# A quantised activation turned by a DMA transpose instead of by TensorE

**Profile.** One profiled execution on the slowest core, in us unless ns is written; L12 is line 12 of the kernel. 1 busy time (PEld: TensorE's weight loads), 2 busy tenths in 40 slices (PEclk: granted clock), 3 DMA queues, 4 the chain that ended last, 5 costly groups with the idle time before them and its releaser, 6 DMA issues.

```text
span 112.0 us, 2778 instructions
## 1 busy us (share of the span) xinstructions
PE 100.5 (90%) x824; PEld 71.6 (64%) x824; DVE 97.5 (87%) x277; ACT 83.7 (75%) x113; POOL 49.0 (44%) x55
## 2 busy tenths in 40 slices
PE   0878994678999999999999999999999997999990
PEld 0423761346776777777777777787868685767860
DVE  5369789999889999898989898989898989999781
ACT  4028579188898897979797888888797979799810
POOL 6568767244524352616171717171616162534300
PEclk9999999999999999999999999999999999999999
DMA  1998355764402631353135305430202020202025
GB/s 22 310 285 284 85 186 187 212 185 110 111 0 83 200 100 19 107 180 101 20 104 177 105 12 120 161 105 12 94 0 94 0 94 0 94 6 97 0 94 187
DMA packets 14427, 12.15 MB, mean 108 GB/s; under 512 B 4308, under 2 KB 13652, under 8 KB 14420
## 3 DMA queue, kind: packets, MB, share of 16 engines
q1 hardware_dynamic: 14020, 11.41, 33.4%
q0 software_dynamic: 400, 0.66, 2.0%
HBM read 7.34 MB, written 4.72 MB: 108 GB/s over the span
## 4 chain that ended last, share of the span: by engine, by line
PE 71%; DVE 11%; issue 5%; DMA 4%; ACT 4%; POOL 1%; SPq 1%; ACTq 0%; POOLq 0%
PE o_ps L399 20%; PE h_ps L362 20%; PE y_ps L351 12%; PE gt_ps L383 12%; DMA w_in<-in_w 4%; DVE g_max L530 3%; PE yt_ps L329 3%; PE h_ps L399 2%; DVE y_max L506 1%; PE h_ps L422 1%; DVE mix L582 1%; ACT g L722 1%; POOL g_mag L307 1%; DVE w_mag L587 1%; PE h_ps L445 1%
## 5 line engine op out<-in xcount | busy, mean ns | idle before, releaser
L307 POOL TENSOR_SCALAR g_mag<-g,g_inv 128x1024 f32<-128x1024 f32 x31 | 35.5, 1145 | 50.1 <-DVE g_inv L548 50.1
L530 DVE TENSOR_REDUCE g_max<-g 128x1 f32<-128x1024 f32 x32 | 38.8, 1212 | 2.7 <-ACT g L722 2.5
L722 ACT ACTIVATE g<-h_ps,h_scale 128x1024 f32<-128x1024 f32 x32 | 35.8, 1120 | 3.0 <-PE h_ps L362 3.0
L729 ACT ACTIVATE g_t<-gt_ps 128x1024 bf16<-128x1024 f16 x30 | 30.8, 1027 | 9.5 <-PE gt_ps L383 9.5
L362 PE MATMUL h_ps<-w_t,y_t 128*128 128x512 bf16 x128 | 32.7, 379 | 0.8 <-DVE y_t L525 0.8
L399 PE MATMUL o_ps<-w_t,g_t 128*128 128x256 bf16 x224 | 29.0, 273 | 0.1
L399 PEld LDWEIGHTS o_ps<-w_t,g_t 128*128 128x128 bf16 x224 | 21.8, 98 | 8.8 <-issue 0.5
L383 PE MATMUL gt_ps<-ident,g_mag 128*128 128x128 f16 x248 | 18.9, 219 | 0.8 <-POOL g_mag L307 0.4
L383 PEld LDWEIGHTS gt_ps<-ident,g_mag 128*128 128x128 f16 x248 | 16.2, 98 | 4.1 <-POOL g_mag L307 0.8
L351 PE MATMUL y_ps<-x_all,mix 128*128 (+1 forms) x64 | 17.9, 403 | 0.4 <-ACT mix L743 0.4
L362 PEld LDWEIGHTS h_ps<-w_t,y_t 128*128 128x128 bf16 x128 | 11.2, 98 | 9.0 <-DVE y_t L525 1.2
(11 more groups left out here) (67 smaller groups left out, 64.8 us busy)
## 6 DMA issues: line engine op xcount, KB each, us to landing
out<-x_all SPq DMA_DIRECT2D x15, 256.0 KB, 2.2
x_all<-in_x SPq DMA_DIRECT2D x7, 512.0 KB
w_in<-in_w SPq DMA_DIRECT2D x2, 512.0 KB, 4.4
w_in<-in_w SPq DMA_DIRECT2D x4, 256.0 KB, 3.0
x_all<-in_x SPq DMA_DIRECT2D x2, 256.0 KB, 5.2
mix_dram<-mix_samples SPq DMA_DIRECT2D x1, 512.0 KB, 3.1
mix<-mix_dram SPq DMA_DIRECT2D x24, 16.0 KB, 1.8
out<-x_all SPq DMA_DIRECT2D x2, 128.0 KB, 1.9
```

Source lines behind the costliest of these rows:

```text
L307: nc.gpsimd.tensor_scalar(g_mag[:, k, :], g[:, k, :], g_inv[:, k:k + 1], MAGIC, ALU.mult, ALU.add).then_inc(g_mag_ready, 1)
L530: nc.vector.tensor_reduce(g_max[:, k:k + 1], g[:, k, :], AX.X, ALU.max, apply_absolute_value=True).then_inc(g_max_done, 1)
L722: nc.scalar.activation(g[:, k, :], h_ps[k % 2][:, :], ACT.Gelu_apprx_tanh, scale=h_scale[:, k:k + 1]).then_inc(g_ready, 1)
L729: nc.scalar.activation(g_t[:, k, :], turned[:, :], ACT.Copy, bias=-HALF_OFFSET).then_inc(g_t_ready, 1)
```

**Old kernel.**

| | before |
|---|---|
| median of 3 runs | 114.49 us (114.38 to 115.18) |
| span of the profiled execution | 112.0 us |
| granted TensorE clock, mean | 1.000 |
| TensorE busy | 100.5 us, 90% |
| VectorE busy | 97.5 us, 87% |
| ScalarE busy | 83.7 us, 75% |
| GpSimd busy | 49.0 us, 44% |
| chain that ended last | TensorE 71%, VectorE 11%, issue 5%, DMA 4%, ScalarE 4% |
| HBM traffic | 7.34 MB read, 4.72 MB written |

**Computes.**

```python
def reference(x, itok, cond_weights, w1, w2):        # x (128, 32, 256) f32
    w = cond_weights[itok]                           # (128, 32, 32)
    y = jnp.einsum('bct,bcd->bdt', x, w)             # mixes the channels of each sample
    h = gelu(bitlinear(y, w1))                       # w1 (1024, 256)
    return x + bitlinear(h, w2)                      # w2 (256, 1024)

def bitlinear(x, w):
    # each row of x: scale = 127 / max|row|, round(x * scale) / scale
    # w: scale = 1 / mean|w|, clip(round(w * scale), -1, 1) / scale
    return jnp.einsum('bsd,hd->bsh', act_quant(x), weight_quant(w))
```

**Modification.** Pairs 0 to 2 go as before. From pair 3 on, ScalarE writes `y_int` as 16-bit integers, SyncE issues a DMA transpose of the 128x512 tile into `y_turned` when `y_int` is ready, and VectorE casts `y_turned` to bf16 in the place in which it copied `yt_ps`. The stores of the last pairs are unrolled to make room for the transposes. The four transposes of each of these 13 pairs go from TensorE.

```diff
+        y_int = sb("y_int", [P, 2, 2 * D], I16)
+        y_turned = sb("y_turned", [P, 2, 2 * D], I16)
...
+            def turn_pair(pair, n):                              # SyncE
+                sp.wait_ge(y_int_ready, pair + 1 - TURNED)
+                sp.wait_ge(y_int_ready, pair + 1 - TURNED)
+                sp.sem_inc(turn_issued, 1)
+                sp.dma_start_transpose(y_turned[:, n, :].rearrange("p (c q) -> p c q", q=P),
+                                       y_int[:, n, :]).then_inc(y_turned_in, 16)
...
             sp.wait_ge(y_ready, 4)
+            turn_pair(3, 1)
             load_mix(3, 1)
             with sp.Fori(1, QUADS // 2 - 1) as i:
                 for parity in range(2):
                     quad = 2 * i + parity
                     store(2 * quad - 4)
+                    turn_pair(2 * quad, 0)
                     sp.wait_ge(x_in, 16 * quad + 32)
                     load_x(QUAD * (quad + 2), QUAD).then_inc(x_in, 16)
                     store(2 * quad - 3)
+                    turn_pair(2 * quad + 1, 1)
                     sp.wait_ge(y_ready, 2 * quad + 2)
                     load_mix(quad + 2, parity)
-            with sp.Fori(2 * (QUADS - 4), TILES // 2 - 1) as pair:
+            for quad in range(QUADS - 2, QUADS):
+                for n in range(2):
+                    store(2 * quad - 4 + n)
+                    turn_pair(2 * quad + n, n)
+            for pair in range(TILES // 2 - 4, TILES // 2 - 1):
                 store(pair)
...
-            def stage1(quad, parity, n):                         # TensorE
-                turn_pair(2 * quad + n - 1, (n - 1) % 2)
-                mix_pair(quad, parity, n)
...
                 if stage1_n is not None:
-                    stage1(i + 1, parity, stage1_n)
+                    mix_pair(i + 1, parity, stage1_n)
                 turn(s - 2, (k - 2) % RING)
...
             def copy_pair(pair, n):                              # VectorE
+                if isinstance(pair, int) and pair < TURNED:
+                    ...
+                else:
+                    dve.wait_ge(y_turned_in, 16 * (pair + 1 - TURNED))
+                    nc.vector.tensor_copy(y_t[:, n, :], y_turned[:, n, :]).then_inc(y_t_ready, 1)
...
             def round_pair(pair, n):                             # ScalarE
...
-                    ins = nc.scalar.activation(y_mag[:, n, e * D:(e + 1) * D], y_ps[:, e * D:(e + 1) * D], ACT.Copy,
-                                               scale=y_inv[:, 2 * n + e:2 * n + e + 1], bias=MAGIC)
+                    ins = nc.scalar.activation(y_int[:, n, e * D:(e + 1) * D], y_ps[:, e * D:(e + 1) * D], ACT.Copy,
+                                               scale=y_inv[:, 2 * n + e:2 * n + e + 1])
+                ins.then_inc(y_int_ready, 1)
```

More of the change, by code:

```diff
@@ L32 @@
 I32 = mybir.dt.int32
+I16 = mybir.dt.int16
 U32 = mybir.dt.uint32
@@ L58, in adaln_ffn @@
     RING = 4
+    TURNED = 3
     WARM_UP = 7, 5, 6
@@ L161, in adaln_ffn @@
         yt_ps_ready = sem("yt_ps_ready")
+        y_int_ready = sem("y_int_ready")
+        y_turned_in = sem("y_turned_in")
+        turn_issued = sem("turn_issued")
         y_t_ready = sem("y_t_ready")
@@ L324, in turn_pair @@
                 pe.wait_ge(y_mag_ready, pair + 1)
-                if not isinstance(pair, int) or pair >= 1:
+                if pair >= 1:
                     pe.wait_ge(y_t_ready, pair)
@@ L346, in mix_pair @@
                 if not isinstance(pair, int) or pair >= 1:
-                    pe.wait_ge(y_mag_ready, pair)
+                    if not isinstance(pair, int) or pair > TURNED:
+                        pe.wait_ge(y_int_ready, pair - TURNED)
+                    else:
+                        pe.wait_ge(y_mag_ready, pair)
                 diag = mix[parity]
@@ L459, in _ @@
             up(1, 1, 0)
-            stage1(1, 1, 0)
+            turn_pair(1, 1)
+            mix_pair(1, 1, 0)
             up(2, 2, 1)
@@ L473, in _ @@
             turn(0, 0)
-            stage1(1, 1, 1)
+            turn_pair(2, 0)
+            mix_pair(1, 1, 1)
             turn(1, 1)
@@ L479, in _ @@
                         step(2 * i + 1 + parity, k, k // 2 if k % 2 == 0 else None, parity)
-            turn_pair(2 * QUADS - 1, 1)
             for k in range(QUAD):
@@ L522, in copy_pair @@
             def copy_pair(pair, n):
-                dve.wait_ge(yt_ps_ready, pair + 1)
-                nc.vector.tensor_scalar(y_t[:, n, :], yt_ps[:, 0:2 * D], -HALF_OFFSET, None,
-                                        ALU.add).then_inc(y_t_ready, 1)
+                if isinstance(pair, int) and pair < TURNED:
+                    dve.wait_ge(yt_ps_ready, pair + 1)
+                    nc.vector.tensor_scalar(y_t[:, n, :], yt_ps[:, 0:2 * D], -HALF_OFFSET, None,
+                                            ALU.add).then_inc(y_t_ready, 1)
+                else:
+                    dve.wait_ge(y_turned_in, 16 * (pair + 1 - TURNED))
+                    nc.vector.tensor_copy(y_t[:, n, :], y_turned[:, n, :]).then_inc(y_t_ready, 1)
             def tile_max(s, k):
@@ L709, in round_pair @@
                 act.wait_ge(y_inv_ready, pair + 1)
-                if not isinstance(pair, int) or pair >= 2:
-                    act.wait_ge(yt_ps_ready, pair - 1)
+                if isinstance(pair, int) and pair < TURNED:
+                    if pair >= 2:
+                        act.wait_ge(yt_ps_ready, pair - 1)
+                    for e in range(2):
+                        ins = nc.scalar.activation(y_mag[:, n, e * D:(e + 1) * D], y_ps[:, e * D:(e + 1) * D],
+                                                   ACT.Copy, scale=y_inv[:, 2 * n + e:2 * n + e + 1], bias=MAGIC)
+                    ins.then_inc(y_mag_ready, 1)
+                    return
                 for e in range(2):
-                    ins = nc.scalar.activation(y_mag[:, n, e * D:(e + 1) * D], y_ps[:, e * D:(e + 1) * D], ACT.Copy,
-                                               scale=y_inv[:, 2 * n + e:2 * n + e + 1], bias=MAGIC)
-                ins.then_inc(y_mag_ready, 1)
+                    ins = nc.scalar.activation(y_int[:, n, e * D:(e + 1) * D], y_ps[:, e * D:(e + 1) * D], ACT.Copy,
+                                               scale=y_inv[:, 2 * n + e:2 * n + e + 1])
+                ins.then_inc(y_int_ready, 1)
             def gelu(s, k, pair):
```

**Effect.** The kernel now needs 1.3% less time.

| | before | after |
|---|---|---|
| median | 114.66 us (20 runs) | 113.14 us (20 runs, 112.23 to 114.44) |
| ratio, 95% interval | | 0.987 (0.984 to 0.989) |
| span of the profiled execution | 112.0 us | 111.0 us |
| TensorE / VectorE / ScalarE busy | 100.5 / 97.5 / 83.7 us | 97.5 / 95.6 / 84.3 us |

The kernel is 1.5 us, 1.3%, faster. That is inside the predicted range and in the predicted direction; the likeliest value, 112.2 us, was 0.9 us too low. Medians and ranges in this document are over all runs, while the ratios leave out runs more than 1.5% above the fastest of their kernel.

What follows compares the result with a forecast made beforehand. The prediction took TensorE's rate to bound the steady part, VectorE close behind at 87% of the span. 0.23 us for each of 13 pairs gave 3.0 us, mostly kept despite DMA latency: 112.2 us, range 111.0 to 122.0.

Steps and rivals of the forecast that it cites:

- the likeliest value: Whole kernel: the latency nearly fits and most of the 3.0 us is kept, giving 112.2 us.
- TensorE's rate bounds the kernel, and a pair gains 0.23 us, not the 0.39 us listed, as long as nothing else becomes the bound: Steady part: TensorE has no wait gaps; its four transposes overlap the next matmuls, so removing them gains 0.23 us per pair.
- the sum: Whole kernel: 0.23 us for each of 13 pairs, 3.0 us, with most of it kept after the DMA latency.
- The cast costs no more than the copy: VectorE, each changed pair: the cast from SBUF costs no more than the 0.41 us of the PSUM copy.
- The transpose lands about 1 us behind the store, 3.0 us or less behind the rounding, and just fits: SyncE's queue: store lands by 69.6, transpose at 70.6, VectorE's copy at 70.72; 3.1 us of room after rounding.
- The ring of rounding, transpose, cast, row maximum and next rounding: Steady pair: takes at least 2.0 + 0.3 + L; latency L over about 3.0 us eats the gain, over 3.2 us slows.
- Most of the 3.0 us is kept: Whole kernel: likeliest case, the DMA transpose's latency nearly fits, so most of the gain stays, at 112.2 us.

**Why the prediction came out as it did.**

The main cause of the measured outcome: TensorE bounded the steady part, and without its four overlapped transposes the period of a pair fell from 5.51 to 5.25 us, where a loop through VectorE and ScalarE became the bound. With a shorter end (0.47 us) that is worth 2.9 us; the latency of the DMA transposes, exposed at three of 13 pairs, gives 1.4 us of it back. Counted, in one trace each, from the third pair's row maximum to the end, the kernel before takes 89.33 us, the changed one 87.77 us, and one that issues no transposes at all 86.39 us.

- **"TensorE's rate bounds the kernel, and a pair gains 0.23 us, not the 0.39 us listed, as long as nothing else becomes the bound": right on TensorE, and the size came out, but something else did become the bound.** A quiet period fell from 5.51 to 5.25 us. With the four transposes put back on TensorE as dead work, and all else as changed, the period was 5.51 us again and the time 114.36 us, near the 114.68 us of the kernel before. From 57 to 93 us the chain that ended last was nearly all TensorE before; after the change it has no TensorE and no DMA in it, only VectorE and ScalarE, and it is the same in the kernel that issues no transposes, with the same 5.25 us. The prediction named VectorE as close behind and did not work out where it would stop the gain; that it stops it about where TensorE's 0.23 us end is luck. The match of the sum is partly luck too: without any DMA transpose the trace is 2.94 us shorter than before, against 13 x 0.23 = 3.0 us, but 2.48 us of it lie in the 12 periods (0.21 us each) and 0.47 us in the end behind the last row maximum.
- **"The cast costs no more than the copy": right.** 0.29 us against 0.41 us. That saving alone makes nothing faster: with the transposes back on TensorE and the short cast kept, the period stayed at 5.51 us. But with TensorE relieved the cast lies on the chain that sets the period, so part of the gain may hang on it: as an estimate from the two durations, up to 0.12 us of the 0.26 us per pair. This was not tested.
- **"The transpose lands about 1 us behind the store, 3.0 us or less behind the rounding, and just fits": right in the steady part.** It is issued 0.5 us behind the rounding and lands 2.4 us later, 2.9 us in all, 0.2 us before the cast. That is 0.7 us behind the store by the median latencies, but the landing does not hang on the store's: with the transpose issued first it took the same 2.4 us. The store ahead of it costs 0.4 us of the queue's time. The ring of rounding, transpose, cast, row maximum and next rounding is real, though it is not what sets the period of 5.25 us: with a second transpose in it, each cast waited, the mean period was 6.50 us and the time 130.7 us. The Trainium skill, "Advanced Engine Details and Errata", section "X-Bar Transpose (TRN2)", says that transposes on this chip are as fast as regular DMAs. In this trace that holds for the landing of one transpose only in part: 128 KB took 2.4 us where a store of 256 KB took 2.3 us, and SyncE's queue was busy with it for 1.22 us instead of 0.39 us.
- **"Most of the 3.0 us is kept": this step failed.** Half was kept, 1.5 us. The sum took one latency for all pairs and treated a near fit as a fit. With 0.2 us of slack, every transpose that is a little later stops VectorE. Two in the middle did (one took 3.0 us to land, the other was issued 0.9 us behind its rounding), with waits of 0.30 and 0.28 us, and the 12 periods took 0.88 us more than without transposes. Issued ahead of the store instead of behind it, the transpose started 0.4 us earlier, both waits went, and the time fell to 112.07 us, close to the predicted value and 1.07 us better than the change as made.
- **The last pair was not in the sum.** The other casts stand behind the result and the row maximum of the next tile in VectorE's order; the last one stands ahead of them, so VectorE reaches it early and waits there for 1.48 us. The kernel before copied that pair 1.1 us behind its rounding, the changed one 2.7 us behind. With the last transpose left out the end was 0.5 us shorter (18.44 against 18.96 us). The changed kernel's timeline shows what the wait held up:

```profile
93.85 1.04 PE L424 MATMUL o_ps<-w_t,g_t 128*128 128x256 bf16 x8
...
96.69 0.29 DVE L551 CAST y_t<-y_turned 128x512 bf16<-128x512 int16 x1 [1.48 <-DMA y_turned<-y_int]
...
97.03 0.48 DVE L586 SCALAR_TENSOR_TENSOR x_all<-o_ps,o_scale,x_all 128x256 f32<-128x256 f32 x1
...
97.65 1.03 PE L424 MATMUL o_ps<-w_t,g_t 128*128 128x256 bf16 x8 [1.12 <-DVE x_all L586]
```

The sums that VectorE adds at 97.03 were ready by 94.9, and TensorE waited 1.12 us for that addition. VectorE had work it could have done in place of waiting. The Trainium skill, "DMA: Bandwidth & Descriptors", section "Rules for kernel authors", advises to issue a DMA early, compute, and wait late, so that the fixed cost overlaps. By that rule the last cast is waited for too early, and the trace agrees: its wait is 1.48 us, and ten of the other twelve casts, which stand behind such work, have none.

What stays open: why single transposes land or are issued late. The sixth pair's took 3.0 to 4.2 us in the five kernels that issue one transpose per pair, and the median was 2.4 us; in the kernel with two per pair none was late (2.5 us each). It is not shown what ran against it. The kernel with both improvements (transpose ahead of the store, last transpose left out) took 112.11 us and so gave nothing more in time, with the sixth pair late by 1.2 us and a start at half the clock in its trace. Not tried were a kernel that keeps the last pair on TensorE, one in which VectorE does the next tile's addition and row maximum ahead of the last cast, and one with TensorE relieved and a cast as long as the copy was.

**What to carry to other kernels.**

Price work taken from a pipelined engine by what the next instruction starts earlier (0.23 us), not by its listed duration (0.39 us), ask which engine bounds the kernel once that one is relieved (here VectorE and ScalarE, at 5.25 us a pair), and then look for the ring that the replacement closes: sum its latencies over one period and ask what is left when one of them is late. A slack of 0.2 us in 5.3 us is no slack. Issue the transfer that something waits for ahead of the one that nothing waits for, and look at the first and the last pass by themselves, where an engine may reach its wait before the work that could hide it.

**What the runs showed of the hardware.**

- A DMA transpose of 128x512 16-bit integers from SBUF to SBUF keeps SyncE's queue busy for 1.22 us, three times the 0.39 us of a 256 KB store, and lands 2.4 us after its issue. In the kernel with two per pair, the second was issued 1.29 us behind the first in the pair shown and landed 2.5 us after its own issue.
- It moves as small packets: 13 transposes added 7,072 packets, all under 512 B (544 each), for 1.70 MB.
- TensorE's granted clock fell to its lower level (1.2 GHz) for about 3.4 us in three traces. In the start of the kernel without transposes it fell within an idle time of 1.38 us that came soon after one of 1.10 us, and the third pair's row maximum came 7.9 instead of 7.0 us after the second's. In the start of the kernel with both improvements it fell at 22.0 us, behind idle times of 1.51 and 0.85 us; the kernel before had 1.54 and 0.85 us there and kept its clock. In the kernel with two transposes per pair it fell at the last cast, near the end of an idle time of 2.51 us.
- Of the 20 runs of the changed kernel, the nine at a mean granted clock of 1.000 took 112.23 to 113.17 us, and the ten at 0.981 to 0.985 took 112.40 to 114.44 us, on the mean 0.7 us more. With 0.5 us at stake in an experiment, this can move the measured time more than the experiment does.
